# Other slot numbers in a software-pipelined two-layer image kernel, with the setup's weight copies issued from ScalarE and part of x loaded first

## The diff under test

A set of slot numbers is moved: pair 0 starts one slot later; `diff`, `sums` and `rstd` come one slot earlier and `den` one later; the second run of depthwise taps starts two slots later; the attention's `logits` comes two slots earlier; and a few statistics, loads and the last split move by one or two slots. In the setup, the middle half of x is loaded ahead of the parameters, and the five copies that pack the convolution weights are issued by ScalarE instead of SyncE. The slots of the last step (`ALONE`) stay.

```diff
-TAP_SLOT = [9, 24]
+TAP_SLOT = [9, 26]
-BESIDE = {'pairs': [9, 18, 24, 30, 36, 44, 51, 60], 'max': 0, 'diff': 1, 'exp': 2, 'scan': 4, 'weigh': 5, 'sums': 6, 'den': 5, 'num': 6, ..., 'var': 13, 'rstd': 14, 'norm': 15, 'wo': 16, 'last': 17}
+BESIDE = {'pairs': [10, 18, 24, 30, 36, 44, 51, 60], 'max': 0, 'diff': 0, 'exp': 2, 'scan': 4, 'weigh': 5, 'sums': 5, 'den': 6, 'num': 6, ..., 'var': 13, 'rstd': 13, 'norm': 15, 'wo': 16, 'last': 17}
-ATT = {'norms': 34, 'logits': 36, 'softmax': 36, 'factors': 37, ...}
+ATT = {'norms': 34, 'logits': 34, 'softmax': 36, 'factors': 37, ...}
-GN1 = {'stats': 21, 'mean': 24, 'spread': 25, 'var': 26, 'scale': 27}
+GN1 = {'stats': 22, 'mean': 24, 'spread': 25, 'var': 26, 'scale': 27}
-STATS_SLOT = [3, 4, 12, 17]
-LOAD_SLOT = [0, 1, 5, 8, 15, 19, 48, 51]
+STATS_SLOT = [3, 4, 12, 16]
+LOAD_SLOT = [0, 1, 5, 10, 15, 19, 48, 51]
-SPLIT_SLOT = [45, 48, 51, 55]
+SPLIT_SLOT = [45, 48, 51, 56]
...
+            load_first(FIRST[0], 0)
             sp.dma_start(par[:], params).then_inc(par_in, 16)
-            for k in range(3):
+            for k in range(1, 3):
                 load_first(FIRST[0], k)
...
-            sp.wait_ge(su_dve, CAST_DVE)
-            pack(wq_a, wq_b, wq_c, w_put)
             put_x(FIRST[0], 0)
...
             act.wait_ge(zeroed, 4)
             split_x(FIRST[0], 0)
+            act.wait_ge(su_dve, CAST_DVE)
+            taps = wq_a[2 * THIRD:C].rearrange("p (y x) o -> p y x o", x=3)
+            act.dma_start(wq_a[C:128], wq_a[0:THIRD]).then_inc(w_put, 16)
+            act.dma_start(wq_b[C:128], wq_a[THIRD:2 * THIRD]).then_inc(w_put, 16)
+            for k in range(3):
+                act.dma_start(wq_c[k * THIRD:(k + 1) * THIRD], taps[:, :, k, :]).then_inc(w_put, 16)
             act.wait_ge(su_dve, LOW_DVE)
```

More of the change, by code:

```diff
@@ L86 @@
 UNIT_SLOT = [4, 5, 18, 19]
-TAP_SLOT = [9, 24]
+TAP_SLOT = [9, 26]
 TAP_PARTS = 8
-BESIDE = {'pairs': [9, 18, 24, 30, 36, 44, 51, 60], 'max': 0, 'diff': 1, 'exp': 2, 'scan': 4, 'weigh': 5, 'sums': 6, 'den': 5, 'num': 6, 'y': 8, 'r': 8, 'sigmoid': 9, 'gate': 11, 'centre': 12, 'square': 12, 'var': 13, 'rstd': 14, 'norm': 15, 'wo': 16, 'last': 17}
+BESIDE = {'pairs': [10, 18, 24, 30, 36, 44, 51, 60], 'max': 0, 'diff': 0, 'exp': 2, 'scan': 4, 'weigh': 5, 'sums': 5, 'den': 6, 'num': 6, 'y': 8, 'r': 8, 'sigmoid': 9, 'gate': 11, 'centre': 12, 'square': 12, 'var': 13, 'rstd': 13, 'norm': 15, 'wo': 16, 'last': 17}
 ALONE = dict(pairs=[7, 13, 19, 25, 31, 37, 43, 49], max=0, diff=0, exp=1, scan=5, weigh=5, sums=8, den=6, num=8, y=9, r=5,
@@ L116, in final @@
     return times is ALONE and j == PAIRS - 1
-ATT = {'norms': 34, 'logits': 36, 'softmax': 36, 'factors': 37, 'taps': 37, 'matrices': 38, 'largest': 39, 'split': 40}
+ATT = {'norms': 34, 'logits': 34, 'softmax': 36, 'factors': 37, 'taps': 37, 'matrices': 38, 'largest': 39, 'split': 40}
 KV_AT = [-3, 0]
-GN2 = dict(stats=0, mean=1, spread=2, var=3, scale=4, bias=5, copied=6, r=20)
-GN1 = {'stats': 21, 'mean': 24, 'spread': 25, 'var': 26, 'scale': 27}
+GN2 = {'stats': 0, 'mean': 1, 'spread': 2, 'var': 3, 'scale': 4, 'bias': 5, 'copied': 6, 'r': 20}
+GN1 = {'stats': 22, 'mean': 24, 'spread': 25, 'var': 26, 'scale': 27}
 STREAM = 2
-STATS_SLOT = [3, 4, 12, 17]
-LOAD_SLOT = [0, 1, 5, 8, 15, 19, 48, 51]
+STATS_SLOT = [3, 4, 12, 16]
+LOAD_SLOT = [0, 1, 5, 10, 15, 19, 48, 51]
 KEEP_SLOT = 22
-SPLIT_SLOT = [45, 48, 51, 55]
+SPLIT_SLOT = [45, 48, 51, 56]
 ORDER = [c for j in range(HALF) for c in (j, NCH - 1 - j)]
```

## The program it belongs to

```python
# layer 0, channel attention (4 heads of 24 channels)
qkv  = dwconv3x3(conv1x1(gn(x), w_qkv), w_qkv_dw);  q, k, v = split(qkv, 3)
attn = softmax(l2norm(q) @ l2norm(k).T * temperature)          # per head, 24x24, over the 4096 pixels
out  = conv1x1(attn @ v, w_proj)
vf   = dwconv3x3(conv1x1(out, w_kv), w_kv_dw)[second half]
x    = x + conv1x1(attn @ vf, w_projf)   # attnf: its softmax inputs come from q and k, as in the kernel's "a" matrices
# layer 1, a recurrence over the 4096 pixels, in both directions
xs = gn(x) as (pixels, channels);  k, v, r = xs @ Wk.T, xs @ Wv.T, xs @ Wr.T
y  = 0.5 * (wkv_scan(k, v) + reversed wkv_scan of the reversed k, v)   # running max o, sums p and q
x  = x + layernorm(sigmoid(r) * y) @ Wo.T
```

## The kernel as it stood

| | before |
|---|---|
| median of 3 runs, us | 1812.8 |
| profiled execution: own time, us | 1817.33 |
| its span, us | 1815.4 |
| granted TensorE clock, mean over the span | 0.919 |
| TensorE (PE) busy, us | 1540.2 (85%) |
| VectorE (DVE) busy, us | 1512.4 (83%) |
| ScalarE (ACT) busy, us | 1006.9 (55%) |
| first 31 us: PE busy | 3.37 |
| 627 to 830 us (one step): PE, DVE, ACT busy | 180.82, 180.24, 119.06 |
| 1644 to 1815 us (only recurrence): PE, DVE, ACT busy | 76.38, 147.45, 102.03 |

### Its profile

One profiled execution on the slowest core, in us unless ns is written; L12 is line 12 of the kernel. 1 busy time (PEld: TensorE's weight loads), 2 busy tenths in 40 slices (PEclk: granted clock), 3 DMA queues, 4 the chain that ended last, 5 costly groups with the idle time before them and its releaser, 6 DMA issues. The chain is left out here.

```text
span 1815.4 us, 26498 instructions
## 1 busy us (share of the span) xinstructions
PE 1540.2 (85%) x9898; PEld 1015.8 (56%) x9898; DVE 1512.4 (83%) x2085; ACT 1006.9 (55%) x1221; POOL 38.1 (2%) x36
## 2 busy tenths in 40 slices
PE   3999998899899998989979998999989898977145
PEld 3966874477545674467744775467744676432011
DVE  4634688987999788987999889998889869898996
ACT  2222465656466554756556654665547565457565
POOL 3200000000000000000000000000000000000000
PEclk9999998999889999999999999999989999986566
DMA  4213111222022021221112120220212120100001
GB/s 114 77 35 99 29 43 42 66 61 71 10 64 78 19 71 32 63 67 46 43 40 76 45 71 20 64 76 10 71 36 59 30 62 10 34 18 0 18 0 35
DMA packets 41075, 86.51 MB, mean 48 GB/s; under 512 B 11856, under 2 KB 18800, under 8 KB 38640
## 3 DMA queue, kind: packets, MB, share of 16 engines
q1 hardware_dynamic: 40944, 84.77, 17.0%
HBM read 36.22 MB, written 12.58 MB: 27 GB/s over the span
## 5 line engine op out<-in xcount | busy, mean ns | idle before, releaser
L666 PE MATMUL banks<-wq_a,x_a 128*128 128x192 f16 (+1 forms) x2376 | 430.4, 252 | 29.9 <-DMA x_c<-low 13.8
L666 PE MATMUL banks<-wq_b,x_b 128*128 128x192 f16 (+1 forms) x2376 | 430.1, 251 | 0.0
L924 ACT ACTIVATE qkT<-banks,pix_mask 128x192 f32<-128x192 f32 (+1 forms) x264 | 109.5, 416 | 365.7 <-PE banks L666 353.4
L666 PEld LDWEIGHTS banks<-wq_a,x_a 128*128 128x128 f16 (+1 forms) x2376 | 240.9, 101 | 64.4 <-issue 53.8
L666 PEld LDWEIGHTS banks<-wq_b,x_b 128*128 128x128 f16 (+1 forms) x2376 | 239.1, 101 | 35.0 <-issue 34.0
L1382 DVE TENSOR_TENSOR_SCAN q_run<-ax,q_run,bx 96x512 f32<-96x512 f32 x120 | 147.4, 1268 | 96.5 <-ACT ax L1032 91.9
L666 PE MATMUL banks<-v_a,a_a 128*96 128x512 f16 x576 | 224.6, 390 | 0.5 <-DMA a_c<-a_a 0.3
L666 PE MATMUL banks<-v_b,a_b 128*96 128x512 f16 x576 | 223.6, 388 | 0.0
L1421 DVE TENSOR_TENSOR_SCAN o_run<-cols,o_run,kv 96x512 f32<-96x512 f32 x128 | 157.2, 1268 | 2.3
L666 PE MATMUL banks<-x_a,wq_a 128*96 128x512 f16 x360 | 148.5, 412 | 9.1 <-DVE low L1302 8.9
L658 PE MATMUL banks<-xs,kvr_scaled 96*96 96x512 f32 x256 | 134.8, 656 | 17.8 <-ACT gate L1007 15.6
(11 more groups left out here) (192 smaller groups left out, 2629.2 us busy)
## 6 DMA issues: line engine op xcount, KB each, us to landing
xst<-x SPq DMA_DIRECT2D x56, 384.0 KB, 3.6
xs<-x SPq DMA_DIRECT2D x15, 768.0 KB, 7.4
x_b<-x_a SPq DMA_DIRECT2D x32, 195.0 KB, 2.5
x_c<-low SPq DMA_DIRECT2D x96, 65.0 KB, 2.1
out<-xs SPq DMA_DIRECT2D x8, 768.0 KB, 4.3
out<-xs SPq DMA_DIRECT2D x14, 384.0 KB, 3.6
v_b<-v_a SPq DMA_DIRECT2D x16, 195.0 KB, 2.5
v_c<-low SPq DMA_DIRECT2D x48, 65.0 KB, 2.0
```

Of the source, the lines that this page charges most:

```text
L666: mm = pe.matmul(dst, stationary, moving, start=(i == 0), stop=(i == n - 1))
L924: act.activation(qkT[0:m, i % QRING, :], QBANK[RING_BANK["q", i]][0:m, 0:QK], ACT.Copy, scale=pix_mask[0:m, i:i + 1]).then_inc(qk_evac, 1)
```

## On the chip

Change in run time: -1.3%.

The changed kernel takes 1789.5 us (1787.8 to 1791.4, four runs) against 1813.0 us for the kernel before (1810.0 to 1815.2), a ratio of 0.9872 with a 95% interval of 0.9853 to 0.9890: 23.5 us less. That lies inside the stated range of 1785 to 1817 us, near its lower end, and the gain is more than twice the 11 us that were forecast.

What follows compares the result with a forecast made beforehand. PE paces up to slot 20, then DVE until the output chunks, so only waits can pay: net 1.3 us per step over seven steps, 9 us, plus 2 us of setup, 1812.8 - 11 = 1802 us, range 1785 to 1817.

Steps and rivals of the forecast that it cites:

- The scans of `sums` delay the product of the softmax to PE by 2 us, mostly in DVE's shadow.: Attention: `sums`, 2.45 us of scans ahead of the softmax, brings its product to PE about 2 us later, mostly hidden by DVE.
- Pair 0's projection hides its wait for the gate.: Pair 0's value projection, each step: one more block of 21 matmuls (2.1 us) covers most of its 2.6 us gate wait.
- The earlier `diff` takes away DVE's 1.97 us idle in slot 39.: Slot 39: ACT gets its exponentials about 1.5 us sooner, taking most of the 1.97 us that DVE idles.
- These terms add up.: Whole kernel: a net 1.3 us per step over seven steps, 9 us, plus 2 us of the setup.
- The later taps save PE 2.2 us, but DVE remains the limit.: Ahead of the group variance: two tap slots fewer take some 2.2 us from PE's first 3.8 us; DVE stays the limit.
- The early `logits` make PE wait for the norms, which eats a part.: Slot 34: `logits` makes PE wait for the norms, mostly in DVE's shadow, eating part of the gain; no separate size.
- The strongest way to slower, PE held at logits and softmax.: PE falls behind DVE, delaying output chunks 2 us in each of eight steps: 1827 us; slower by over 0.3%: 0.16.
- `rstd`, the statistics, the loads and the last split: not in the sum.: Moves within each step for which the prediction counted no gain or cost of their own.
- The setup gives about 2 us.: Setup: with ScalarE issuing the weights, image copies follow the split of x, ending at 22.9 us; about 2 us, once.

## Looking back

### Why the prediction was wrong

**The direction was right, the size not.** Forecast were 11 us less, 1802 us; measured were 23.5 us less, 1789.5 us (ratio 0.9872, 0.9853 to 0.9890). The step that failed is the term set off against the gains: the prediction booked the earlier `sums` as a cost, since its 2.45 us of scans now stand ahead of the softmax, and put the later `den` at nothing. Its gains per step were about 2.1 us behind the gate and most of 1.97 us in slot 39, and only 1.3 us net were counted, so more than 2 us a step went off for `sums` and `logits`. Measured, the attention's chain (the slots from the norms to the last scale, 34 to 39) got 2.7 us longer over seven steps, 0.4 us a step, and the rest of the step 3.7 us shorter. The moves of `sums` and `den` together are what keeps the chain so short, and the gain hangs on them. With `sums` and `den` alone put back, all else as changed, the kernel took 1819.0 us against 1814.5 us for the kernel before on the same chip, ratio 1.0032 (1.0012 to 1.0053): the whole gain is gone and a little more.

**The main cause.** The other moves, pair 0 and `diff` above all, shorten the stretch from slot 39 to the next step's slot 34: by 22.0 us over six steps in the changed kernel. But they load DVE and ACT just where DVE walks the attention's chain, five slots in which DVE, PE and ACT hand small results to each other. There, with `sums` and `den` as before, one chain took 29.7 us; in the changed kernel it took 24.9 us, in the kernel before 23.8 us. Of the 4.8 us between the first two of these, 4.65 us are waits of DVE: 1.72 us for the softmax's exponential, 1.56 us for PE's product and 2.07 us for its next one, against 0, 0 and 0.70 us. Over seven chains the difference is 29.5 us (204.0 against 174.5 us), which is the loss that was measured. So `sums` and `den` together gain nothing in the rest of the step (1088.9 against 1090.2 us); they keep the chain from eating what the others gain.

How they do it can be read from the queues. Pairs start six slots apart (18, 24, 30, 36), so slot `p + 6` of one pair is slot `p` of the next. With `diff` moved into slot `p` and `sums` left in `p + 6`, slot 36 holds the last pair's scans of `sums` (2.45 us) and `num`, and the next pair's `max` and `diff` (1.21 us): 8.0 us lay between the softmax's product on DVE and the matrix that PE waits for next, against 6.7 us in the kernel before and 5.5 us in the changed kernel, where `sums` has gone ahead of the softmax. PE's wait for that matrix was 3.65 us with `sums` and `den` back, and 1.16 us in the changed kernel. Behind the long wait the granted clock of TensorE was 0.52 and PE's product took 3.19 us; behind the short one it was 1.00 and the product took 1.69 us. That is DVE's wait of 1.56 us, and the slow matmuls that follow make the next one. And `den`, put back in its earlier slot, has its two activations of 1.06 us and their wait for DVE ahead of the softmax's exponential. The Trainium skill, "PSUM — Partial Sum Buffer", section "Engine vs sequencer instructions", calls the queues of ScalarE and VectorE strict FIFO; the traces agree, the 0.32 us exponential stood behind an 8.74 us wait that had nothing to do with it. The split between the two moves is argued from these rows, not shown: they were undone only together, so whether the earlier `sums` pays by itself stays open.

**The other steps, one by one.**

- *The scans of `sums` delay the product of the softmax to PE by 2 us, mostly in DVE's shadow.* PE's wait there stayed what it had been, 3.8 us. What counted was the next link, the matrix for PE, which came 5.5 instead of 6.7 us behind the softmax's product. This was the failed step: it looked at the link that gets later and not at the one behind it, and left `den` out.
- *Pair 0's projection hides its wait for the gate.* Right: 2.6 us became 0.5 us. What was not foreseen is the clock: the projection had run at a granted clock of 0.57 (609.5 to 613 us) and took 3.29 us; now it runs at 1.00 and takes 1.96 us. A new wait of 1.2 us ahead of the `r` projection takes a third of that back. Put back alone the move costs some 6 us (1797.7 us, ratio 0.9903, 0.9867 to 0.9938).
- *The earlier `diff` takes away DVE's 1.97 us idle in slot 39.* Right, it is gone, and came back with `diff` put back alone, 10.6 us in six steps. The term was booked at its size there, but the time also moved elsewhere; in all the move is worth some 8 us (1800.9 us, ratio 0.9914, 0.9890 to 0.9938).
- *These terms add up.* They do not. In the kernel before, the two moves alone gave 1817.8 us against 1814.5 us, ratio 1.0024 (1.0012 to 1.0037): the rest got 13.2 us shorter and the seven chains 15.1 us longer.
- *The later taps save PE 2.2 us, but DVE remains the limit.* Right on both: PE's wait for the variance fell by 2.0 us and returned at the norms. With the taps put back the kernel took 1787.9 us (ratio 0.9848, 0.9824 to 0.9871), no slower than with them moved. In the one profile of each, the chains got 7.8 us shorter without the move; the timed intervals overlap, so the move gains nothing and may cost a little.
- *The early `logits` make PE wait for the norms, which eats a part.* The wait came, 4.0 us in one step, and cost nothing that can be told: with `logits` put back the ratio is 0.9877 (0.9853 to 0.9901).
- *The strongest way to slower, PE held at logits and softmax.* PE was held there, 7.8 us in one step, and the kernel still got faster, and putting `logits` back changed nothing. That DVE sets the pace through these slots fits both, and is argued.
- *`rstd`, the statistics, the loads and the last split: not in the sum.* None of them was undone. Pair 0 and `diff` alone shortened the rest by 13.2 of the 22.0 us, and undoing the taps or `logits` lengthened it by 2.7 and 1.4 us in one profile each, so some 5 us are left to these moves or to how they act together. The earlier `rstd` took away 16.9 us of DVE's waits for it, but DVE's wait for the product behind it rose from 2.1 to 22.7 us.
- *The setup gives about 2 us.* It gave 1.5 us at the first matmul.

Of the 26.1 us between the two profiled spans, 22.0 us lie in the six stretches between the chains, about 2 us each in the setup, in the first stretch and behind the last chain, and the chains give back 2.4 us.

### What to carry to other kernels

In a software pipeline whose engines hand small results to each other, moving one event is to be judged by the queue up to the next link of that chain, not by the event's own wait: here 2.45 us of scans ahead of the softmax's product left PE's wait for it at 3.8 us, and with them behind it, beside the earlier `diff`, PE's wait for the next link was 3.65 instead of 1.16 us. Moves need not add up: two that looked like half of the gain when undone one at a time gave nothing by themselves. So undo each part, then also try the supposed cause alone. Where a helper engine's queue holds a short, urgent instruction, nothing that itself waits for a third engine should stand ahead of it.

### What the runs showed of the hardware

The clock makes a short wait of PE dearer than it looks. In the kernel before PE idled 2.59 us for the gate; the granted clock from 609.5 to 613 us was 0.57, close to the lower of the two levels (1.2 of 2.4 GHz), after 1.00 before it, and the four 512-column float matmuls took 3.29 us. After an idle time of 0.52 us the clock from 603 to 606.5 us was 1.00 and they took 1.96 us. The Trainium skill, "TensorE: Matmul & The Clock Gate", part 1, says that the clock gate passes half of the pulses or all, by how busy the array has been; the trace agrees, with these two levels. Over the whole run PE's busy time fell by 20.3 us with the same instructions, and with pair 0 alone put back it was 1537.6 us, 17.7 us above the changed kernel, while the time rose by only some 6 us: most of the busy time that comes from the slow clock behind the gate is not on the path that sets the end here. In the attention's chain it is: with `sums` and `den` back, a product that DVE waits for took 3.19 us at a granted clock of 0.52, behind 3.65 us of idle time, and 1.69 us at 1.00 in the changed kernel, behind 1.16 us.
